# Joints between four stages of a fused kernel: loads, first evictions and first norms change places with steps of the neighbouring stage

### What is the reference?

```python
# layer 1 ("hy"): long convolution by an FFT-like transform
up = layernorm(x) @ in_w + in_b;  uc = short_conv3(up);  x0, x1, v = split(uc)
y = irfft(rfft(v * x1) * rfft(k));  out = ((y + v * x1 * filt_bias) * x0) @ out_w + out_b
# layer 2 ("cm"), the channel mix, on sequences of 512 tokens
out = sigmoid(xr @ W_r.T) * (relu(xk @ W_k.T) ** 2 @ W_v.T)     # xr, xk: mixes of x and the token before
# layer 3 ("la"), linear attention in chunks of 128, then three levels ("t")
M = zeros;  for each chunk c:  y = M q + (q k^T * mask) v;  M += v k^T
x = x + y @ wo;  h = layernorm(x)
for l in range(3): h = gelu(h @ cms_w1[l] + cms_b1[l]) @ cms_w2[l] + cms_b2[l]
out = x + h
# layer 4 ("t" too): experts mixed per batch, then one gelu MLP per batch
...
```

### What does the change do?

No operation is added, removed or resized, but for one wait of TensorE. Generators get more yield points, and `program` calls them in a new order. On SyncE the mix's first two loads stand ahead of the convolution's store of its last batch but one, and attention's load of block 2 (`front.load(sp, 1, 0)`) stands ahead of the mix's last step, of its last waits and of the levels' constant and weight loads. On GpSimd `keep(0, 0)` stands ahead of the mix's last step. On ScalarE `queries(0, 0)` and `keys(0, 0)` stand ahead of the mix's last step, in which the norm of its last block is applied. On VectorE the levels' first two statistics stay ahead of attention's last block, and their two norms stand behind its first half. On TensorE the first `forward(0)` waits for all but the last of the filter's values.

```diff
@@ -414,7 +414,9 @@
         sp.wait_ge(hy["stored"], 16 * BATCH)
         steps.rest(6)
         yield
-        steps.more(6)
+        steps.more(5)
+        yield
+        steps.more(1)
         for s in stored:
             sp.wait_ge(s, 16 * NBLK // 2)
         yield
@@ -461,7 +463,9 @@
         yield
         steps.more(2)
         yield
-        steps.more(2)
+        steps.more(1)
+        yield
+        steps.more(1)
         yield
 
     def scalar(act):
@@ -957,7 +965,7 @@
         yield
         front.norm(dve, 0, 1)
 
-        def body(p, par, first, last):
+        def first_half(p, par, first, last):
             ahead = not (isinstance(p, int) and p == END - 1)
             scores(p, par, 0)
             if not last:
@@ -970,6 +978,9 @@
             scores(p, par, 1)
             y_low(p, par, 0)
             keep_state(p, par, 1)
+
+        def second_half(p, par, first):
+            ahead = not (isinstance(p, int) and p == END - 1)
             scores(p, par, 2)
             if not first:
                 total(*before(p, par))
@@ -981,7 +992,14 @@
             y_low(p, par, 2)
             keep_state(p, par, 3)
 
+        def body(p, par, first, last):
+            first_half(p, par, first, last)
+            if not last:
+                second_half(p, par, first)
+
         yield from rounds(dve, NBLK, body)
+        yield
+        second_half(END - 1, 1, False)
         y_low(END - 1, 1, TT - 1)
         yield
         total(END - 1, 1)
@@ -1800,6 +1818,8 @@
         yield
         for b in range(2):
             front.stats(dve, 0, b)
+        yield
+        for b in range(2):
             front.norm(dve, 0, b)
         dve.memset(ones[:, :], 1.0).then_inc(ones_done, 1)
         yield
@@ -2341,7 +2361,9 @@
         yield
         steps = Steps(sp, BATCH, AHEAD, BEHIND, body)
         steps.skip(2)
-        steps.rest(2)
+        steps.rest(3)
+        yield
+        steps.more(1)
         yield
         store(*LAST)
         yield
@@ -2779,6 +2801,8 @@
         turn_vx((2, 3))(0, 0)
         next(filt)
         turn(0)(0, 1)
+
+        pe.wait_ge(lf["done"], lf["count"] - 1)
         forward(0)(0, 0)
         turn(1)(0, 1)
         pe.wait_ge(padded, 1)
@@ -2834,13 +2858,15 @@
                 next(c)
                 next(h)
                 next(c)
+                next(h)
                 next(c)
                 next(h)
                 next(c)
                 next(l)
                 next(c)
+                next(l)
+                next(c)
                 next(e)
-                next(l)
                 next(l)
                 next(l)
                 next(e)
@@ -2906,6 +2936,8 @@
                 next(c)
                 next(l)
                 next(c)
+                next(l)
+                next(e)
                 next(l)
                 next(e)
                 next(l)
```

### Where does the old version spend its time?

The page is one execution under the profiler, slowest core; times in us unless marked ns, Lnnn a source line. Parts: engine busy times, 40 slices in busy tenths (PEclk is TensorE's granted clock), DMA queues, the critical chain, the costliest instruction groups (busy, mean ns, idle before and its releaser), DMA issues.

```text
span 2923.5 us, 43096 instructions
## 1 busy us (share of the span) xinstructions
PE 2753.1 (94%) x16116; PEld 2121.5 (73%) x16116; DVE 1717.1 (59%) x3382; ACT 1431.5 (49%) x2352; POOL 677.1 (23%) x677
## 2 busy tenths in 40 slices
PE   5799999869979999989999999999999999999997
PEld 2365565547757878878878787878787877778897
DVE  6698899747746676654535354534444353556665
ACT  3444434236634444336655455554555455545553
POOL 0244345437731221110101010110101010211112
PEclk8999999989989999999999999999999999999999
DMA  2245665545640110120101032321333133577641
GB/s 89 45 86 114 119 136 104 102 101 133 157 108 31 43 43 29 36 107 10 44 15 44 15 115 102 134 103 58 130 138 137 44 123 130 183 242 267 199 111 58
DMA packets 176299, 291.36 MB, mean 100 GB/s; under 512 B 13107, under 2 KB 136965, under 8 KB 166928
## 3 DMA queue, kind: packets, MB, share of 16 engines
q1 hardware_dynamic: 150160, 238.95, 24.8%
q0 software_dynamic: 25984, 50.34, 9.7%
HBM read 188.59 MB, written 67.11 MB: 87 GB/s over the span
## 4 chain that ended last, share of the span: by engine, by line
PE 75%; DMA 7%; DVE 6%; POOL 4%; issue 3%; ACT 3%; SPq 1%; POOLq 0%; DVEq 0%; ACTq 0%
PE t_pg L98 8%; PE t_pg L100 8%; PE t_pg L99 8%; PE t_pH L98 4%; PE t_pH L100 4%; PE t_pH L99 4%; PE t_pH L1236 4%; PE t_pH L1238 4%; PE t_pH L1237 4%; DMA hy_pm<-hy_pm 4%; PE la_pA L98 2%; POOL hy_yf L2366 2%; PE la_pA L100 2%; PE t_pT L1944 2%; PE la_pA L99 2%
## 5 line engine op out<-in xcount | busy, mean ns | idle before, releaser
L1213 DVE TENSOR_TENSOR t_gp_lo<-t_gp_lo_whole,t_gp_hi 128x512 fp32r<-128x512 f32 x512 | 415.6, 814 | 713.1 <-ACT t_gp_hi L1208 711.0
L1203 ACT ACTIVATE t_gp_lo_whole<-t_pg,t_b 128x512 f32<-128x512 f32 x384 | 261.9, 682 | 411.2 <-PE t_pg L100 406.1
L98 PE MATMUL t_pg<-t_hp_hi,t_w_lo 128*128 128x512 f32 x1024 | 407.6, 398 | 0.0
L100 PE MATMUL t_pg<-t_hp_hi,t_w_hi 128*128 128x512 f32 x1024 | 404.1, 395 | 0.0
L99 PE MATMUL t_pg<-t_hp_lo,t_w_hi 128*128 128x512 f32 x1024 | 404.0, 395 | 0.0
L1208 ACT ACTIVATE t_gp_hi<-t_gp_lo_whole 128x512 fp32r<-128x512 f32 x512 | 323.7, 632 | 16.3
L1236 PE MATMUL t_pH<-t_w_hi,t_gp_lo 128*128 128x256 f32 x1024 | 289.9, 283 | 0.0
L1238 PE MATMUL t_pH<-t_w_hi,t_gp_hi 128*128 128x256 f32 x1024 | 287.0, 280 | 0.0
L1237 PE MATMUL t_pH<-t_w_lo,t_gp_hi 128*128 128x256 f32 x1024 | 286.7, 280 | 0.0
L98 PEld LDWEIGHTS t_pg<-t_hp_hi,t_w_lo 128*128 128x128 f32 x1024 | 193.5, 189 | 47.9 <-ACT t_gp_lo_whole L1203 10.1
L100 PEld LDWEIGHTS t_pg<-t_hp_hi,t_w_hi 128*128 128x128 f32 x1024 | 193.6, 189 | 44.8
(11 more groups left out here) (255 smaller groups left out, 5331.5 us busy)
## 6 DMA issues: line engine op xcount, KB each, us to landing
t_tw<-expert_rows_dram SPq DMA_DIRECT2D x64, 1024.0 KB, 7.2
hy_pm<-hy_pm POOLq DMA_DIRECT2D x64, 512.0 KB, 4.8
t_xres<-x_after SPq DMA_DIRECT2D x32, 512.0 KB, 5.5
t_base<-base_rows_dram SPq DMA_DIRECT2D x64, 256.0 KB, 7.8
batch_weights<-t_mw SPq DMA_DIRECT2D x64, 256.0 KB, 2.3
t_raw<-batch_weights SPq DMA_DIRECT2D x128, 128.0 KB, 6.6
hy_x<-u_dram SPq DMA_DIRECT2D x16, 512.0 KB, 5.7
hy_zy<-u_dram POOLq DMA_DIRECT2D x8, 1024.0 KB, 9.6
```

The source lines that it names most:

```text
L98: pe.matmul(out, w_lo, x_hi, start=start, stop=False)
L100: return pe.matmul(out, w_hi, x_hi, start=False, stop=stop)
L1203: act.activation(self.g[s], self.pg[s][:, :], ACT.Gelu_apprx_tanh, bias=bias).then_inc(self.g_done, 1)
L1213: dve.tensor_tensor(self.gp[s][1][:, :], self.g[s], self.gp[s][0][:, :].bitcast(F32), ALU.subtract).then_inc(self.lo_done, 1)
```

### What were the times without the change?

| what | value |
|---|---|
| median of 3 executions | 2923.74 us (2921.78 to 2933.01) |
| the profiled execution, its own time | 2925.44 us |
| its span | 2923.5 us |
| TensorE matmul busy (PE) | 2753.1 us, 94% |
| VectorE busy (DVE) | 1717.1 us, 59% |
| ScalarE busy (ACT) | 1431.5 us, 49% |
| GpSimd busy (POOL) | 677.1 us, 23% |
| mean granted TensorE clock | 0.974 |
| chain that ended last | PE 75%, DMA 7%, DVE 6%, POOL 4%, issue 3%, ACT 3% |

### Faster or slower?

Change in run time: -0.99%.

| | before | changed |
|---|---|---|
| median, 4 executions each | 2925.22 us (2921.78 to 2933.01) | 2898.34 us (2894.42 to 2898.54) |
| ratio | | 0.9901 (95% interval 0.9879 to 0.9923) |
| profiled execution, span | 2925.44 us, 2923.5 us | 2898.47 us, 2896.5 us |
| PE busy | 2753.1 us | 2747.6 us |
| DVE, ACT, POOL busy | 1717.1, 1431.5, 677.1 us | 1715.9, 1431.0, 675.2 us |

The kernel became 26.9 us faster. The engines do the same work in both; what went is, in the main, time in which TensorE stood still or ran at a low clock. The chain of waits has the same shares within a point (PE 76%, DMA 6%, DVE 6%).

A forecast was written before the change was run, and what follows sets the result against it. TensorE was taken to bound the kernel inside the stages, standing still at the joints. Gains and new waits summed as 1.5 + 15.5 + 5 + 5 - 4 = 23 us, so 2901 us, range 2893 to 2914 us.

The forecast's parts named there:

- The two waits of that joint: Mix to attention: queries' eviction starts some 8 us earlier, the 7.5 us wait behind block 2's load goes; sum 15.5 us.
- The clock: Near-half clock behind two of the waits loses 4.5 and 3.7 us; 5 of these 8.2 us counted as gain.
- New waits: 4 us against the gain: later last mix norm and levels' weight loads, and norms standing between attention's halves.
- The filter's wait: TensorE's changed wait for the filter's values, expected to cost nothing.
- Attention to levels: A 6.1 us wait holding two norms and GpSimd's two answers; about 5 us should go, the statistics stay.
- Convolution to mix: Mix's first load waited behind a store, delaying VectorE's statistics and last additions; only 1.5 us of gain counted.
- The way to slower: Levels' later weight loads hold ScalarE and VectorE in attention's first blocks, 9 us or more twice; 27 us back, 2927 us.

### Why the time fell as predicted, and where the sum was off

A joint is the stretch where one stage hands over to the next. What it gives is read from matched instructions of TensorE: by how much the stretch became shorter against the one profile of the kernel before. Seven profiles are compared with it: two of the changed kernel, and five of it with one step put back or, once, put back in part.

**The main cause.** Of the 26.9 us, about 21 come from the joint of the mix and attention, and they come from two steps, of which one is worth nothing without the other. Attention's first queries and keys are now evicted ahead of the mix's last norm on ScalarE (TensorE's wait for them was 10.0 us before and is 2.0 after), and attention's load of its third block of 512 tokens is issued at 829.8 us, ahead of the mix's last store and of the levels' small loads, instead of at 851.4 us (the wait of TensorE that hung on it was 7.5 us before and is gone). With the load put back alone this joint gave -0.2 us and the kernel took 2920.5 us beside 2927.4 before; TensorE then waited 17.5 us behind it. With the queries' and keys' eviction put back alone the joint gave 12.7 us and the kernel took 2907.7. With both steps it gave 20.7 to 21.9 us in five profiles. So the early load is worth 12.7 us alone, and the early queries 8 to 9 us, but only on top of it.

**The two waits of that joint, priced at 15.5 us.** Right in mechanism and in size: 8.0 and 7.5 us went. But the prediction added the two waits as if each step were worth its own wait. The sum was right because both steps were made; the time at which the load arrives is set by SyncE's list, and a step that only brings TensorE to it earlier earns nothing.

**The clock, priced at 5 us of 8.2.** This term was mis-sized. At the mix-attention joint the gain of 20.7 us less the waits of 15.5 leaves 5.2 us; at the attention-levels joint 8.1 less 5.7 leaves 2.4: 7.6 us in all. In the second profile of the changed kernel it was again about 7.5 us, 6.6 and 0.9. Most of it is one stretch: the 9 us at 0.50 behind the wait of 7.5 us went in full, 4.5 us. The prediction left out a third slow stretch of the kernel before, right behind the queries' wait (window, length, busy per engine, PEclk, DMA share, GB/s):

```profile
836.00:842.00 6.00, 5.69 (x16) 4.59 (x17) 0.00 (x0) 2.76 (x6) 2.42 (x2) 0.55 0.64 87
```

At 0.55 it costs 2.7 us. The changed kernel has a slow stretch of its own there in one profile (824 to 829 us at 0.67, 1.7 us) and none in the other (823 to 829 us at 1.00), though TensorE waited 2.0 us in both. By the Trainium skill, "TensorE: Matmul & The Clock Gate", section "What's actually happening", the array is throttled by default and activity releases it; the rows agree for the long waits: 0.50 and 0.55 behind waits of 7.5 and 10.0 us, and 1.00 at 842 to 848 us once the wait of 7.5 us is gone.

**New waits, priced at 4 us.** The mechanism was right, the price too high. The mix's last norm on ScalarE waits behind the keys' eviction and starts 1.0 us after its factors are there (828.3 and 829.3 us); the last store follows, and behind it, at 849.5 us, the first weight loads of the levels. Before the change these were issued at 850.5 us, but the rest of the kernel now gets to them some 24 us earlier. So ScalarE waits 1.0 us for them (the load lands at 858.3 us), VectorE 3.1 us for ScalarE, and TensorE 1.6 us for the masked scores behind, where it waited 0.5 before; behind that the clock was 0.51 for 7 us:

```profile
863.00:870.00 7.00, 7.00 (x55) 5.17 (x55) 6.96 (x19) 0.38 (x1) 1.89 (x6) 0.51 0.01 2
```

The lead over the kernel before fell there from 24.9 to 22.9 us, which is 2.0 us of cost. In the second profile of the changed kernel TensorE waited 0.5 us at this place, as before, and the cost was nil; over the seven profiles this wait is 0.5 to 1.8 us. That attention as a whole lost only 0.3 us in the first is luck: some 35 us further on the kernel before has a slow stretch (918 to 925 us at 0.76), which the changed one has not. The norms in the middle of attention's last block added no wait of TensorE to those that stood there before.

**The filter's wait, priced at nothing.** That held. TensorE now waits 0.6 us for the filter's values ahead of the convolution's first forward product, where it waited for none, and 6.2 us instead of 7.0 ahead of the second; all seven profiles show the same.

**Attention to levels, about 5 us.** The wait fell from 6.1 to 0.4 us. With the norms put back alone TensorE waited 6.0 us again and the joint's gain was gone; with the norms only moved behind both statistics it waited 3.3, and the clock behind that was 0.51 for 8 us, much as behind the 6.1 us before. So 2.7 us of the wait were GpSimd's answers and 2.9 the norms, and without both the clock of the same stretch (1241 to 1246 us) was 1.00 in one profile of the changed kernel and 0.66 in the other.

**Convolution to mix, 1.5 us.** Measured 1.9 in the joint, of which 1.3 go when the mix's first loads are put back. What the last 0.6 us are wasn't isolated.

**Where the rest went.** The joints sum to 30.7 us, and the convolution gave 2.1 more, for a reason that stays open; 5.8 us were lost again in the levels and experts, which the change doesn't touch. One and the same wait, for a transfer of base weights, is seen in three rows of the stretch around it (columns as above). In the kernel before, with 2.4 us of waiting:

```profile
2725.00:2740.00 15.00, 12.58 (x80) 9.45 (x79) 7.87 (x21) 7.21 (x12) 2.52 (x3) 1.00 1.09 299
```

In the changed kernel, with 2.8 us:

```profile
2696.00:2713.00 17.00, 14.16 (x75) 10.08 (x74) 7.12 (x21) 6.10 (x10) 2.44 (x3) 0.80 1.08 304
```

In the changed kernel, executed once more, with 2.4 us:

```profile
2692.00:2709.00 17.00, 14.61 (x88) 11.01 (x88) 8.91 (x22) 7.72 (x12) 2.06 (x3) 1.00 1.08 304
```

The clock fell behind it in one execution of the changed kernel and not in the other. So this part of the loss, 3.1 us from one product to the next against the kernel before, is chance and not a price of the change. That the clock gave more than its price, that the new waits cost less, and that this loss came against them, is why the sum of 23 us came within 4 of the measured one; that closeness is in part luck.

**The way to slower.** The prediction feared that the levels' weight loads, behind a later last store, would hold ScalarE and VectorE for 9 us or more, twice. That path is the one described above, and it does lie in the chain that ended last (the load, ScalarE, VectorE, the scores). But VectorE was held for 3.1 us and once, and attention's load no longer stood behind these loads.

### What carries over to other kernels?

At a joint of two stages, read each engine's list for the first step of the new stage, and ask what stands ahead of it; then find the wait that is fixed in time (a transfer issued late) before pricing any step that only brings an engine to it earlier. Issue the transfer first: the queries' step earned nothing with the late load and 8 to 9 us with the early one. Then look for the next transfer that is fixed in time: here it was the levels' weights, for which no engine had waited in the kernel before. The waits of TensorE of 3.3, 6.1, 7.5 and 10.0 us each had 6 to 9 us at about half clock behind them, which cost 2.7 to 4.5 us, so price both; the slow stretch did not shrink in proportion to the wait.

### What did the runs show of the hardware?

- One load held for stores and small transfers in SyncE's list cost more than its own time. In the kernel before it took 9.0 us, but ahead of it stood a wait for the last store, which was issued at 841.4 us and landed at 844.2, and 17 issues of 0.25 to 0.43 us each (844.2 to 851.3 us). By the Trainium skill, "DMA: Bandwidth & Descriptors", section "Anatomy of one DMA — SWDGE (gpsimd) path", a wait on a semaphore is made by the issuing sequencer before dispatch, and the DMA engines don't wait; the timeline of SyncE's list agrees for its own issues: none of them starts between 841.8 and 844.2 us.
- Short waits bring the clock down only sometimes. Behind the same wait of 2.0 us it was 0.67 in one execution of the changed kernel and 1.00 in another. Behind 1.2 us of waiting in the convolution 16 products took 5.4 us in the kernel before; in the changed kernel, behind 0.4 us, they took 3.7. The stretch 226 to 235 us (columns as above) of the kernel before, at 0.81:

```profile
226.00:235.00 9.00, 7.33 (x33) 6.11 (x34) 5.13 (x7) 3.49 (x7) 1.79 (x2) 0.81 0.75 115
```

  and of the changed kernel, at 1.00:

```profile
226.00:235.00 9.00, 7.60 (x37) 5.78 (x38) 7.59 (x9) 5.36 (x9) 1.52 (x1) 1.00 0.79 116
```

- Stretches between the joints moved by up to 5 us from profile to profile (attention -2.9 to 1.8 us, the levels and experts -0.8 to -5.8), in part for such reasons, while the joints with the same edit agreed within 1.2 us at the large one and within 3 us at the one to the levels. For steps worth one or two us, matched instructions of two traces told more than the medians of four executions.
